# Copies of queries and keys grouped by head, each group on its own semaphore, and an exponential asked for in the fill

## What was changed

In each step SyncE still issues six copies of the same sizes. The order becomes: for each head its two copies that `scores_n` reads (semaphore `dup_in[head]`), then the `QSH` copies of both heads (semaphore `qsh_in`). `scores_n` waits for the first head's copies at group 0 and for the second's at group 2, and `scores_t` waits for `QSH` at its group 0. ScalarE and VectorE, before they overwrite `halves`, wait for three semaphores in place of one. In the fill, ScalarE runs a one-column exponential ahead of the conversion of the remaining weights.

```diff
-        dup_done = [sem("dup_done0"), sem("dup_done1")]
+        dup_in = [[sem(f"dup_in{h}_{p}") for p in range(2)] for h in range(2)]
+        qsh_in = [sem("qsh_in0"), sem("qsh_in1")]
...
                     for h in range(2):
                         own = slice(DH * h, DH * h + DH)
-                        sp.dma_start(stack[0:DH, r, 0:3, h, :], halves[own, p, 0:3, :]).then_inc(dup_done[p], 16)
-                        sp.dma_start(stack[0:DH, r, QSH, h, :], halves[own, p, 2, :]).then_inc(dup_done[p], 16)
-                        sp.dma_start(stack[DH:P, r, 1:3, h, :], halves[own, p, 1:4:2, :]).then_inc(dup_done[p], 16)
+                        sp.dma_start(stack[0:DH, r, 0:3, h, :], halves[own, p, 0:3, :]).then_inc(dup_in[h][p], 16)
+                        sp.dma_start(stack[DH:P, r, 1:3, h, :], halves[own, p, 1:4:2, :]).then_inc(dup_in[h][p], 16)
+                    for h in range(2):
+                        own = slice(DH * h, DH * h + DH)
+                        sp.dma_start(stack[0:DH, r, QSH, h, :], halves[own, p, 2, :]).then_inc(qsh_in[p], 16)
...
                 if c == 3:
+                    a.activation(dummy[:, 2:3], dummy[:, 2:3], ACT.Exp).then_inc(table_done, 1)
                     weights_high_rest(0)
                     weights_high_rest(1)
...
                 if i == 0:
-                    wait(act, dup_done[r], halfcount(s, 96, 0))
+                    for copied in (dup_in[0][r], dup_in[1][r], qsh_in[r]):
+                        wait(act, copied, halfcount(s, 32, 0))
...
                 if i == 0:
-                    wait(dve, dup_done[r], halfcount(s, 96, 0))
+                    for copied in (dup_in[0][r], dup_in[1][r], qsh_in[r]):
+                        wait(dve, copied, halfcount(s, 32, 0))
...
             def scores_t(m, u):
                 if u == 0:
+                    pe.wait_ge(qsh_in[m[1] % 2], halfcount(m, 32, 32))
                     pe.wait_ge(shift_in[m[1] % 2], halfcount(m, 16, 16))
...
             def scores_n(m, g):
-                if g == 0:
-                    pe.wait_ge(dup_done[m[1] % 2], halfcount(m, 96, 96))
+                if g in (0, 2):
+                    pe.wait_ge(dup_in[g // 2][m[1] % 2], halfcount(m, 32, 32))
```

More of the change, by code:

```diff
@@ L172, in build @@
         sd_done, rs_done = sem("sd_done"), sem("rs_done")
+        table_done = sem("table_done")
         xt_mm, xh_done, xl_done = sem("xt_mm"), sem("xh_done"), sem("xl_done")
```

## The program it belongs to

```python
h = layernorm(x)                                   # x: (4, 512, 128)
q, k, v = h @ Q_w + Q_b, h @ K_w + K_b, h @ V_w + V_b
p = softmax(where(causal, -1e5, q @ k.T / 8))
x = x + (p @ v) @ O_w + O_b
x = x + moe(layernorm(x))    # top 2 of 8 experts, silu(up1) * up2, down
```

## Where the time went without the edit

| | before |
|---|---|
| time, median of 3 runs | 398.93 us (398.37 to 399.13) |
| the profiled execution: its time, its span | 398.56 us, 396.7 us |
| TensorE matmuls busy | 366.2 us, 92% |
| VectorE busy | 355.3 us, 90% |
| ScalarE busy | 296.9 us, 75% |
| GpSimd busy | 232.2 us, 59% |
| mean granted clock of TensorE | 0.979 of full |
| chain of waits, by engine | PE 72%, DVE 15%, issue 7%, ACT 3%, DMA 1% |

### Profiler output for the unedited kernel

The page is one execution under the profiler, slowest core; times in us unless marked ns, Lnnn a source line. Parts: engine busy times, 40 slices in busy tenths (PEclk is TensorE's granted clock), DMA queues, the critical chain, the costliest instruction groups (busy, mean ns, idle before and its releaser), DMA issues.

```text
span 396.7 us, 14408 instructions
## 1 busy us (share of the span) xinstructions
PE 366.2 (92%) x4734; PEld 266.3 (67%) x4734; DVE 355.3 (90%) x1305; ACT 296.9 (75%) x566; POOL 232.2 (59%) x204
## 2 busy tenths in 40 slices
PE   6566899999999999999999999999899986999994
PEld 2223577777777777777877778778699943566663
DVE  5878889999999999999999999999987789899996
ACT  1676988899888898899988989899864363455551
POOL 8105577767677677767777677774660023455553
PEclk9889999999999999999999999999999989899998
DMA  8499543455334543455334543455000000000003
GB/s 195 87 219 230 141 90 81 90 120 114 80 80 104 118 96 80 87 111 118 81 80 101 117 100 80 86 117 147 10 3 2 3 0 2 0 0 0 0 0 107
DMA packets 42477, 32.51 MB, mean 82 GB/s; under 512 B 10033, under 2 KB 41937, under 8 KB 42449
## 3 DMA queue, kind: packets, MB, share of 16 engines
q1 hardware_dynamic: 42448, 32.14, 36.8%
HBM read 5.85 MB, written 1.05 MB: 17 GB/s over the span
## 4 chain that ended last, share of the span: by engine, by line
PE 72%; DVE 15%; issue 7%; ACT 3%; DMA 1%; SPq 1%; DVEq 1%; ACTq 0%
PE bank L968 10%; PE bank L969 10%; PE bank L970 10%; PE bank L1073 7%; PE bank L1059 7%; PE bank L1060 7%; PE bank L1087 4%; PE bank L1089 4%; PE bank L1088 4%; PE bank L1127 4%; PE bank L1061 3%; DVE arena L770 3%; DVE arena L946 2%; DVE arena L786 1%; DVE arena L778 1%
## 5 line engine op out<-in xcount | busy, mean ns | idle before, releaser
L424 POOL TENSOR_TENSOR arena<-arena 128x512 f16<-128x512 f32 x152 | 179.7, 1192 | 79.3 <-ACT arena L531 68.8
L968 PE MATMUL bank<-arena 128*128 (+3 forms) x528 | 119.3, 260 | 12.1 <-DVE arena L936 5.1
L969 PE MATMUL bank<-arena 128*128 (+3 forms) x528 | 120.7, 261 | 0.0
L770 DVE CUSTOM_DVE_ANT_0 arena<-bank,arena 128x128 bf16<-128x128 f32 (+3 forms) x256 | 117.5, 487 | 2.4 <-issue 2.1
L970 PE MATMUL bank<-arena 128*128 (+3 forms) x528 | 118.4, 260 | 0.0
L524 ACT ACTIVATE arena<-bank 128x512 f32<-128x512 f32 x160 | 95.4, 597 | 19.8 <-PE bank L1061 18.7
L531 ACT ACTIVATE arena<-arena 128x512 f16<-128x512 f32 x128 | 81.3, 635 | 0.0
L1059 PE MATMUL bank<-arena 128*128 128x128 f16 (+3 forms) x256 | 76.7, 299 | 0.7 <-ACT arena L524 0.6
L1060 PE MATMUL bank<-arena 128*128 128x128 f16 (+3 forms) x256 | 73.3, 299 | 0.0
L968 PEld LDWEIGHTS bank<-arena 128*128 128x128 f16 (+1 forms) x528 | 51.9, 99 | 31.6 <-DVE arena L786 7.0
L441 POOL TENSOR_TENSOR arena<-arena 128x512 f16<-128x512 f32 x32 | 37.1, 1159 | 56.6 <-ACT arena L624 49.8
(11 more groups left out here) (97 smaller groups left out, 585.6 us busy)
## 6 DMA issues: line engine op xcount, KB each, us to landing
arena<-arena SPq DMA_DIRECT2D x64, 192.0 KB, 2.8
arena<-arena SPq DMA_DIRECT2D x64, 128.0 KB, 2.4
arena<-arena SPq DMA_DIRECT2D x64, 64.0 KB, 2.4
arena<-in_L_attn_x_dram SPq DMA_DIRECT2D x4, 256.0 KB, 4.0
arena<-in_L_ffn_up_proj_dram SPq DMA_DIRECT2D x2, 512.0 KB, 5.4
out_dram<-arena SPq DMA_DIRECT2D x4, 256.0 KB, 2.3
arena<-in_L_attn_Q_w_dram SPq DMA_DIRECT2D x1, 512.0 KB, 5.2
arena<-in_L_attn_K_w_dram SPq DMA_DIRECT2D x1, 512.0 KB, 4.5
```

The source lines that it names most:

```text
L424: g.tensor_tensor(Pl[:, n[1] % 2, u, :], P32[:, (5 * n[1] + u) % 4, :], Ph[:, n[1] % 2, u, :], ALU.subtract).then_inc(pl_done, 1)
L770: v.tensor_tensor_reduce(junk[:, idx % 2, first:first + n], sn_b[idx % 2][:, first:first + n], mask[:, S - n:S], -1.0 / SC, 3e38, ALU.add, ...
L968: pe.matmul(dst, ah, bh, start=first, stop=False)
L969: pe.matmul(dst, ah, bl, start=False, stop=False)
```

## Timing with the edit

Change in run time: +0.59%.

The changed kernel takes 400.54 us (median of 5 runs, 400.25 to 401.26) against 398.56 us of the kernel before (398.37 to 399.13, 5 runs). The ratio is 1.0059 with a 95% interval of 1.0042 to 1.0076: 2.0 us slower. The profiled execution of the changed kernel took 401.26 us with a span of 399.3 us, 2.6 us more than the span before. TensorE's mean granted clock was 0.962 (0.979 before), its matmuls were busy 370.2 us (366.2 us before); VectorE 355.5 us and ScalarE 297.4 us did what they did before.

The account below looks back on a forecast made before the run. The prediction took the loop over the heads as bound by TensorE, whose work the change leaves alone, so gains could lie only in the fill. Terms -0.3 + 0.9 - 1.0 + 0.2 = -0.2 us gave 398.7 us, range 397.6 to 399.8 us.

Parts of the forecast that it names:

- third term: Two more waits per step on TensorE, ScalarE and VectorE, mostly read ahead of the work: 0.2 us lost in all.
- First term: In the fill, the first head's scores start about 2 us earlier on two copies; only 0.3 us reaches the chain.
- Second term: In the fill, the table load moved ahead of weight conversions costs about 0.9 us and gives back an estimated 1.0 us.
- clear loss: Extra waits costing about 0.04 us in each of 32 steps, giving 400 us; chance 0.18 of slower by over 0.2%.

## Review

### Why the prediction was wrong

The prediction was 398.7 us with a range of 397.6 to 399.8 us, no difference; the kernel took 400.54 us and lies outside. It took four terms: -0.3 us for earlier first scores, +0.9 us and -1.0 us for the moved table load, and +0.2 us for the extra waits.

**The step that failed is the third term, "such waits are mostly read ahead of the work; I count 0.2 us in all".** No row stood behind this 0.2 us. The extra waits cost 1.13 us in five rounds of the loop, and they are the main cause of the loss: these 1.1 us, a little less in one kernel, are there in every profile of a kernel with more waits and in none without. With one semaphore split in three, ScalarE, which writes the high half of the queries and keys, and VectorE, which writes the low half, each have two more waits in a step ahead of it. In the kernel before, with two waits added on ScalarE alone, on counters long reached, the kernel went from 398.54 to 400.59 us (ratio 1.0060, 1.0036 to 1.0083), as much as the whole change (1.0059), though the loop explains only 1.14 us of it. With two such waits on VectorE alone it went to 402.15 us (1.0097). With the copies in the new order on one semaphore and no extra wait it took 398.68 us (1.0004, 0.9981 to 1.0027). A round of the loop is four steps. The time of five rounds, from bias copy to bias copy, sorts all kernels in two groups:

| kernel | five rounds |
|---|---|
| before | 162.52 us |
| before, new order of the copies | 162.50 us |
| before, early exponential | 162.50 us |
| before, two more waits on ScalarE | 163.66 us |
| before, two more waits on VectorE | 163.63 us |
| changed, no such waits on VectorE | 163.35 us |
| changed, no early exponential | 163.68 us |
| changed | 163.65 us |

Where it comes from can be seen step by step. The prediction was right that a wait is mostly free: an ordinary step, here the one from 112.21 us on, takes 8.04 us in the changed kernel and 8.05 us before. The steps before and after it do not stay the same. TensorE transposes the maxima once in each step; before:

```profile
101.91 0.27 PE L1101 MATMUL bank<-arena 128*8 128x128 f32 x1
110.22 0.27 PE L1101 MATMUL bank<-arena 128*8 128x128 f32 x1
118.27 0.27 PE L1101 MATMUL bank<-arena 128*8 128x128 f32 x1
126.38 0.27 PE L1101 MATMUL bank<-arena 128*8 128x128 f32 x1
```

and after:

```profile
103.80 0.27 PE L1109 MATMUL bank<-arena 128*8 128x128 f32 x1
112.21 0.27 PE L1109 MATMUL bank<-arena 128*8 128x128 f32 x1
120.25 0.27 PE L1109 MATMUL bank<-arena 128*8 128x128 f32 x1
128.43 0.27 PE L1109 MATMUL bank<-arena 128*8 128x128 f32 x1
```

The first step of each four contains the renewal of the bias: 8.31 us before, 8.41 us after. There VectorE waits for its own bias copy and ScalarE waits for it too, so what stands in their queues behind that wait comes in full. VectorE's idle time behind the bias grows from 0.24 to 0.35 us (0.61 us the first time), ScalarE's half comes 0.07 to 0.08 us later, VectorE's low half follows the later of the two, and TensorE, which has to wait for that low half before it writes the values in its place, stands idle 0.34 instead of 0.24 us. The third step, 8.11 against 8.18 us, is the one at the head of the loop, and ScalarE's half is late there too. In the kernel before it starts 1.04 us behind the transposition at 118.27 us, with 0.30 us idle ahead of it, and in the changed kernel 1.11 us behind the one at 120.25 us:

```profile
121.36 0.69 ACT L598 ACTIVATE arena<-bank,arena 128x512 f16<-128x512 f32 x1 [0.38 <-PE bank L977]
```

The two steps give 0.17 us for each round, 0.85 us in five. The other 0.28 us fell in the first of them, which took 32.95 us and in which VectorE stood idle 0.61 us behind the bias; with VectorE's extra waits taken away it took 32.68 us.

For ScalarE the trace shows what the time goes into. With two waits more it has one more wait instruction of 38 ns between the bias copy and its half, in the changed kernel as in the kernel before with the two waits added. The Trainium skill, Perfetto Trace Analysis, section Identifying Dependency Chains, says that an instruction with several waits may have semaphore instructions of their own put ahead of it; the trace agrees with this row of 38 ns. For VectorE the 0.11 us, and the 0.37 us of the first round, lie between two operations on registers and under no row, so what holds it there stays open.

Either engine's extra waits are enough, and they don't add, because both delays are parallel ways to the same low half. That is why taking away VectorE's alone gave back only 0.3 us of the 1.13 us. No kernel ran with TensorE's extra waits alone, nor the changed kernel without those of both other engines; a part of theirs in the loop isn't excluded, but nothing is left for it to explain, as the kernel before with ScalarE's two alone takes the same 163.66 us.

**First term, earlier first scores for 0.3 us: there was almost nothing to gain.** The prediction held that the first scores would start about 2 us earlier and that the transposition behind them would then wait for the normalisation, which ends at 23.83 us, and no longer start at 24.16 us. In the kernel before it did not start at 24.16 us; it was already waiting for the normalisation:

```profile
23.88 0.72 PEld L975 LDWEIGHTS bank<-arena 128*128 128x128 f32 x4 [0.23 <-ACT arena L470]
...
23.95 1.06 PE L975 MATMUL bank<-arena 128*128 128x128 f32 x4
```

The 24.16 us of the chain is only where the modelled end of the matmul ahead of it falls. And in the changed kernel the scores did not start 2 us earlier. They started at 23.44 us, straight behind the projection of the third step, which stands ahead of them in TensorE's order and ran at the half clock in this execution. The first maxima came at 24.12 instead of 24.20 us. The prediction looked at what stands behind the scores and not at what stands ahead. With the order of the copies alone there was no gain at all.

**Second term, the table: right in kind and nearly in size.** It forecast 0.9 us lost at the fourth step and 1.0 us given back at the fifth. With the early exponential alone in the kernel before, the fourth step, at the full clock, grew by 1.03 us. Comparing the changed kernel with and without the early exponential, the fourth step lost 1.49 us and the fifth gave back 1.04 us, a net loss of 0.45 us; but in the stretch from 30 to 35 us the granted clock was 0.66 with it and 1.00 without, and two kernels without it whose clock was 0.66 there too had a fourth step of 7.52 and 7.53 us, where it is 6.91 us at 1.00. So about the whole net loss can be the clock's. Whether the moved load brings the lower clock with it was not tested. With the early exponential alone in the kernel before the median rose by 1.2 us (ratio 1.0026, 1.0006 to 1.0046), and in its profiled execution the give-back was lost to a fall of the clock to 0.66 in the stretch from 40 to 45 us. The rows show 1.28 us for the load; the Trainium skill, ScalarE: Activation LUTs, section What ACT_TABLE_LOAD costs, gives 1283 ns for it and the trace agrees.

**What the prediction left out: the clock of the fill.** In the profiled execution of the changed kernel TensorE's granted clock was 0.50 from 15 to 25 us (0.98 and 0.70 before), which is the lower of the two levels, 1.2 GHz. The transposition of the maxima that ends the third step came 0.90 us late, at 31.56 us, ahead of any effect of the table. TensorE's clock had already fallen when the first changed instruction, a copy at 17.65 us, was issued, and it differs between kernels that do the same up to there: from 15 to 17.65 us it was 0.97 in the kernel before and 0.70 in the one with the order of the copies alone. So it is not charged to the change. Single executions scatter (23 of the kernel before: 397.2 to 401.3 us), and the clock has a part in it; that limits what can be said of terms below half a microsecond.

With 1.13 us for the waits in place of 0.2, nothing for the scores, and 1.03 and -1.04 us for the table, the sum from 398.56 us is 399.7 us. The other 0.9 us of the measured time are not located. They are as large as the 0.9 us that ScalarE's two waits alone added beyond the loop, and the profiled fills scatter by as much: the sixth transposition came at 53.24 us before and at 54.43 us with the order of the copies alone, whose median did not rise.

In its warning the prediction said that a clear loss would need about 0.04 us from the waits in each of 32 steps and would give 400 us (1.28 us in place of the 0.2 us gives 399.8 us). That size is what came in the loop, 0.17 us in four steps, but in two of the four and not in each. It was given a chance of 0.18, with no look at the steps in which an engine stands idle ahead of its waits.

### What to carry to other kernels

Splitting one semaphore in several, to let one reader start sooner, puts more waits on every other engine that needs all of them. Price these waits in the steps in which an engine stands idle ahead of them, as behind a wait for itself or for a partner, and at the head of a loop, since in the others they are hidden; here two satisfied waits in a step cost 1.1 to 1.3 us over the loop. Before forecasting a gain from data that land sooner, read both neighbours of the reader in its engine's order: the one behind it and the one ahead.

### What the runs showed of the hardware

A wait that is always satisfied isn't free on ScalarE or VectorE where the engine has been idle. Two of them added 0.07 us on ScalarE and 0.10 to 0.11 us on VectorE behind the renewed bias, 0.08 and 0.15 us on ScalarE at the head of the loop (in the changed kernel, and in the kernel before with two waits more), and 0.37 us on VectorE the first time round the loop, where the kernel with the old number of waits showed 0.24 us idle in the first round as in the last. Two waits on ScalarE can share one wait instruction, of 38 ns.

The clock fell in different places in executions of nearly the same kernel. In the stretch from 340 to 350 us it was granted at 0.86 in the kernel before, at 0.83 in the changed kernel and in all others but one, and at 1.00 with the order of the copies alone. Before, and with the order of the copies alone:

```profile
340.00:350.00 10.00, 10.00 (x82) 0.86 0.00 0
```

```profile
340.00:350.00 10.00, 10.00 (x93) 1.00 0.00 0
```

The execution at 1.00 needed 162.1 us from the last bias copy to the end of its span, the others 163.8 to 163.9 us; between it and the kernel before there is no difference in the code of that stretch.
